# Graph attention layer on 8 cores: the first stage reordered on ScalarE, TensorE, VectorE and GpSimd

## The edit

On ScalarE, the second low part is copied ahead of pair 5, the third ahead of pair 6; the third high part stays behind pair 6. On TensorE, 18 matmuls on a tile of zeros run at the start, 4 more in each step of the loop of turns and dots, and a few between the low parts; their results go to a bank nobody reads. `spread_s(0)` comes ahead of all low parts, and four low parts use four banks instead of two. On GpSimd the first adjacency load is issued ahead of the fourth batch of `norm_scalars`, not behind it. On VectorE, `set_s_steep(0)` and `set_s_lo(0)` move to the front, and the masks and dot products of the first stage change places.

```diff
+    H_HI_ACT = [0, 1, 2]
+    LO_BANKS = [4, 5, 2, 3, 4, 5]
+        filler = gated[:, 0, 0, :]
...
 # GpSimd
-            for n in range(4):
+            for n in range(3):
                 norm_scalars(n)
             load_adj(0, 0)
+            norm_scalars(3)
             load_adj(0, 1)
             norm_scalars(4)
...
 # ScalarE
             take_s_row(0)
             low_part_of_h(0)
             open_pair(0, 4)
+            low_part_of_h(1)
             open_pair(0, 5)
-            low_part_of_h(1)
+            low_part_of_h(2)
             open_pair(0, 6)
             high_part_of_h(2)
-            low_part_of_h(2)
             low_part_of_h(3)
...
 # VectorE
+            nc.vector.memset(filler, 0.0).then_inc(filler_ready, 1)
             for k in range(K):
                 norm_stats(k)
             sum_dot(8, 0)
             sum_dot(9, 0)
+            set_s_steep(0)
+            set_s_lo(0)
+            sum_dot(10, 0)
             make_masks(0, 0)
             open_pair(0, 0)
             open_pair(0, 1)
             search(0, 1)
-            sum_dot(10, 0)
             sum_dot(11, 0)
             make_masks(0, 1)
             open_pair(0, 2)
             search(0, 2)
-            set_s_steep(0)
             sum_dot(12, 0)
-            set_s_lo(0)
-            sum_dot(13, 0)
-            make_masks(0, 2)
             open_pair(0, 3)
             search(0, 3)
+            make_masks(0, 2)
+            sum_dot(13, 0)
             sum_dot(14, 0)
             sum_dot(15, 0)
             make_masks(0, 3)
...
 # TensorE
+                    pe.wait_ge(h_lo_by_act, 4)      # in multiply, u == 0
...
+            def fill(count):
+                for _ in range(count):
+                    nc.tensor.matmul(acc_rest[:, :], ident_h[:, 0, :], filler, start=True, stop=True)
+
             pe.wait_ge(consts_ready, CONSTS)
+            pe.wait_ge(filler_ready, 1)
+            fill(18)
             spread_first_rows()
             pe.wait_ge(columns_loaded, 16)
             for k in range(len(TURNED) + 1):
                 if k < len(TURNED):
                     turn_h(k)
+                if k == 0:
+                    pe.wait_ge(spread_taken, 1)
                 if k > 0:
                     sum_dots(k - 1)
-            sum_h_lo(0)
+                fill(4)
             spread_s(0)
-            for m in range(1, 4):
+            for m in range(4):
                 sum_h_lo(m)
+                fill(2)
+            fill(4)
             pe.wait_ge(searched, 5)
-            keep_clock(3)
+            keep_clock(5)
             turn_best(0)
             keep_clock(4)
             spread_gate(0)
```

More of the change, by code:

```diff
@@ L48, in gnn_layer @@
     DVE_OPENS_0 = [0, 1, 2, 3, 7]
+    H_HI_ACT = [0, 1, 2]
+    H_HI_CAST = [3, 4, 5, 6, 7]
+    TURNED_BEHIND = {2 * k + 1: (k,) for k in range(8)}
+    LO_BANKS = [4, 5, 2, 3, 4, 5]
     PE_LO = [0, 1, 2, 3, 4, 5]
@@ L66, in gnn_layer @@
     SUM_S_AT = {1: (), 2: (K, K + 1, K + 1, K + 2), 3: (2 * K, 2 * K + 1, 2 * K + 2, 2 * K + 2)}
-    H_HI_ORDER = [0, 1, 2]
-    H_HI_CAST = [3, 4, 5, 6, 7]
     H_LO_AT = {1: 4, 2: 5, 3: 6, 5: 7}
@@ L168, in gnn_layer @@
         h_hi_cast = {k: sem(f"h_hi_cast{k}") for k in H_HI_CAST}
+        filler_ready = sem("filler_ready")
         h_lo_by_dve = sem("h_lo_by_dve")
@@ L386, in low_part_of_h @@
                 act.wait_ge(h_lo_summed, m + 1)
-                nc.scalar.activation(h_lo[:, PE_LO[m], 0:H], acc[BANKS - 2 + m % 2][:, 0:H], ACT.Copy).then_inc(h_lo_by_act, 1)
+                nc.scalar.activation(h_lo[:, PE_LO[m], 0:H], acc[LO_BANKS[m]][:, 0:H], ACT.Copy).then_inc(h_lo_by_act, 1)
             def open_pair(b, k):
@@ L467, in _ @@
                     nc.scalar.activation(bias_steep[:, :], turn_ps[:, 0, 0:1], ACT.Copy, scale=STEEP).then_inc(spread_taken, 1)
[L468 to L471, removed]
+                for k in TURNED_BEHIND.get(t, ()):
+                    take_turned(k)
+                    if k > 0:
+                        take_dots(k - 1)
             high_part_of_h(0)
@@ L882, in sum_h_lo @@
                 t = PE_LO[m]
-                pe.wait_ge(h_hi_ready, H_HI_ORDER.index(t // 2) + 1)
+                pe.wait_ge(h_hi_ready, H_HI_ACT.index(t // 2) + 1)
                 if m == 0:
@@ L886, in sum_h_lo @@
                     pe.wait_ge(turned_dots_ready, len(TURNED))
[L887 to L890, removed]
+                if LO_BANKS[m] in LO_BANKS[:m]:
+                    pe.wait_ge(h_lo_by_act, LO_BANKS.index(LO_BANKS[m]) + 1)
+                nc.tensor.matmul(acc[LO_BANKS[m]][:, 0:H], ident_f[:, :], h_full[:, t, :], start=True, stop=False)
+                nc.tensor.matmul(acc[LO_BANKS[m]][:, 0:H], minus_ident[:, :], h_hi[:, t, 0:H], start=False,
                                  stop=True).then_inc(h_lo_summed, 1)
             def keep_clock(count):
-                pe.wait_ge(h_hi_ready, H_HI_ORDER.index(0) + 1)
+                pe.wait_ge(h_hi_ready, H_HI_ACT.index(0) + 1)
                 for _ in range(count):
@@ L922, in _ @@
             spread_gate(0)
-            sum_h_lo(4)
-            sum_h_lo(5)
+            for m in range(4, 6):
+                sum_h_lo(m)
             keep_clock(4)
```

## The program it belongs to

```python
# x: (8, 2048, 512) f32, adj: (8, 2048, 2048) 0/1, w_src, w_dst: (512,)
h = jnp.maximum(layernorm(x), 0.0)
s_src = jnp.einsum('bnh,h->bn', h, w_src)
s_dst = jnp.einsum('bnh,h->bn', h, w_dst)
scores = leaky_relu(s_src[:, :, None] + s_dst[:, None, :] + attn_b[0], 0.2)
scores = jnp.where(adj + eye == 0, -jnp.inf, scores)
out = x + jnp.einsum('bij,bjh->bih', softmax(scores, axis=-1), h)
```

## Where the time went without the edit

| what | value |
|---|---|
| time, median of 3 runs | 226.03 us (225.99 to 226.26) |
| the profiled execution's own time | 226.51 us |
| its span, slowest of 8 cores | 224.7 us (cores: 222.1 to 224.7) |
| PE / DVE / ACT / POOL busy | 208.4 (93%) / 168.3 (75%) / 138.6 (62%) / 38.4 (17%) us |
| granted TensorE clock, by core | 0.997 to 1.000 |
| first product in PE (L827) starts at | 48.69 us |

### Its profile

One profiled execution on the slowest core, in us unless ns is written; L12 is line 12 of the kernel. 1 busy time (PEld: TensorE's weight loads), 2 busy tenths in 40 slices (PEclk: granted clock), 3 DMA queues, 4 the chain that ended last, 5 costly groups with the idle time before them and its releaser, 6 DMA issues.

```text
span 224.7 us, 4508 instructions; the slowest of 8 cores (222.1 to 224.7 us)
## 1 busy us (share of the span) xinstructions
PE 208.4 (93%) x1729; PEld 122.7 (55%) x1729; DVE 168.3 (75%) x302; ACT 138.6 (62%) x206; POOL 38.4 (17%) x65
## 2 busy tenths in 40 slices
PE   1399998779999999999999999999999999999993
PEld 1099974335555555555555555555655555555551
DVE  0759994899999989999995589999638696552005
ACT  3196967678999666696975477799416275441000
POOL 2474960080000009100000510000006000000000
PEclk9999999999999999999999999999999999999999
DMA  6969999999991007989910297200006941000005
GB/s 119 290 253 191 141 187 228 186 174 197 187 172 23 1 3 98 169 142 197 211 32 3 41 165 170 93 3 0 0 3 94 173 138 67 3 0 3 0 0 187
DMA packets 14265, 24.41 MB, mean 109 GB/s; under 512 B 1059, under 2 KB 7971, under 8 KB 14244
## 3 DMA queue, kind: packets, MB, share of 16 engines
q0 software_dynamic: 9472, 15.47, 44.1%
q1 hardware_dynamic: 4624, 8.65, 12.4%
q10 hardware_dynamic: 148, 0.01, 0.0%
HBM read 21.24 MB, written 4.19 MB: 113 GB/s over the span
## 4 chain that ended last, share of the span: by engine, by line
PE 81%; DVE 8%; ACT 3%; DMA 3%; issue 3%; DVEq 0%; POOL 0%; ACTq 0%; POOLq 0%
PE acc L829 20%; PE acc L828 20%; PE acc L827 20%; PE acc L876 6%; PE acc L867 3%; PE acc_rest L840 3%; PE acc_rest L844 3%; DMA x_sb<-in_x 3%; PE acc_rest L842 3%; DVE score L642 2%; ACT open_d L396 1%; DVE prob_lo L649 1%; PE acc L889 1%; DVE best L570 1%; DVE stats L512 1%
## 5 line engine op out<-in xcount | busy, mean ns | idle before, releaser
L827 PE MATMUL acc<-h_hi,prob_hi 128*128 128x460 f16 x256 | 91.3, 357 | 1.1 <-DVE prob_lo L649 1.1
L829 PE MATMUL acc<-h_hi,prob_lo 128*128 128x460 f16 x256 | 91.4, 357 | 0.0
L828 PE MATMUL acc<-h_lo,prob_hi 128*128 128x460 f16 x256 | 91.4, 357 | 0.0
L436 ACT ACTIVATE prob<-score,dots 128x512 f32<-128x512 f32 x64 | 43.4, 715 | 21.3 <-DVE score L642 21.2
L656 DVE SCALAR_TENSOR_TENSOR prob_lo<-prob,prob_hi 128x1024 f16<-128x1024 f32 x30 | 36.7, 1223 | 11.8 <-ACT prob_hi L451 11.5
L451 ACT ACTIVATE prob_hi<-prob 128x1024 f16<-128x1024 f32 x30 | 31.7, 1057 | 16.8 <-PE acc L829 14.7
L829 PEld LDWEIGHTS acc<-h_hi,prob_lo 128*128 128x128 f16 x256 | 24.8, 97 | 25.0
L827 PEld LDWEIGHTS acc<-h_hi,prob_hi 128*128 128x128 f16 x256 | 24.7, 97 | 20.3 <-DVE prob_lo L649 1.6
L317 POOL DMA_DIRECT2D mask<-gate_row x11 | 14.4, 1795 | 121.5 <-ACT gate_row L425 121.5
L828 PEld LDWEIGHTS acc<-h_lo,prob_hi 128*128 128x128 f16 x256 | 24.8, 97 | 18.6
L642 DVE SCALAR_TENSOR_TENSOR score<-s_row,d_steep,mask 128x512 f32<-128x512 f32 x44 | 31.1, 749 | 0.0
(11 more groups left out here) (73 smaller groups left out, 203.5 us busy)
## 6 DMA issues: line engine op xcount, KB each, us to landing
mask<-in_adj POOLq DMA_DIRECT2D x16, 512.0 KB, 18.1
mask<-gate_row POOLq DMA_DIRECT2D x11, 512.0 KB, 8.8
x_sb<-in_x SPq DMA_DIRECT2D x8, 512.0 KB, 11.2
out<-x_sb SPq DMA_DIRECT2D x16, 256.0 KB, 3.0
h_hi<-h_full POOLq DMA_DIRECT2D x5, 256.0 KB, 11.4
w_src_b<-in_w_src SPq DMA_DIRECT2D x1, 256.0 KB, 5.7
score<-in_w_dst ACTq DMA_DIRECT2D x1, 2.0 KB
score<-in_b ACTq DMA_DIRECT2D x1, 0.0 KB
```

The source lines that it names most:

```text
L436: nc.scalar.activation(prob[:, q % 2, half, :], score[:, q % 2, half, :], ACT.Exp, bias=dots[:, j, 0:1]).then_inc(prob_ready, 1)
L827: nc.tensor.matmul(out_main, p_hi, hi[:, 0:MAIN], start=start, stop=False)
L828: nc.tensor.matmul(out_main, p_hi, lo[:, 0:MAIN], start=False, stop=False)
L829: last = nc.tensor.matmul(out_main, p_lo, hi[:, 0:MAIN], start=False, stop=stop)
```

## Timing with the edit

New time over old: 0.9876, so faster.

The kernel took 0.9876 of the time before (95% interval 0.9844 to 0.9907): 226.01 us became about 223.2 us, with single executions at 222.85 and 223.63 us. In two of the four executions one or two cores ran 225.5 to 231.3 us at a lower granted clock, which made 229.22 and 233.06 us; the ratio leaves them out, and experiments 4 to 6 come back to such cores.

What follows compares the result with a forecast made beforehand. Bound by a chain, not a busy engine: TensorE's dots, ScalarE's row of s and pairs, VectorE's searches, the fold. 2.56 less 0.6, plus 0.6, less 0.3, about 2.2 us, gives 223.8 us (222.0 to 226.3 us).

Steps and rivals of the forecast that it cites:

- what the fold gains would reach the end nearly whole: Behind the fold, gate, scores and products follow in order and products keep TensorE busy, so its gain reaches the end.
- the row of s ahead of the low parts would remove 2.56 us: ScalarE's 2.56 us wait behind a slow low part goes; it can take the row at about 32.7 us.
- the filler would bring 0.6 us, out of the waits for dots: If filler brings TensorE to the fast speed, ScalarE's waits for dots shrink; 0.6 us of gain counted.
- some 1 us: Size the prediction gave ScalarE's waits for TensorE's dots, which the fast speed would shrink.
- normalising tile 8 waits for GpSimd's scalars at 21.0 us: Before the last dots: this wait remains even at the fast speed, so little is won before 21.0 us.
- The two speeds: TensorE, granted clock 1.00 throughout: same pair of f32 matmuls takes 2.04 us at 31.9 us, 1.10 us at 39.4 us.
- one more low part ahead of the last opened pair would cost 0.6 us: Ahead of pair 6: one more low part precedes it, costing about 0.6 us against the gain.
- VectorE's list would end the fold near 40 us: VectorE's list, masks later, ends the fold near 40 us, not 42.5 us, allowing about 2.5 us of gain at most.
- the earlier adjacency load would cost 0.3 us in contention with x: Adjacency load competes earlier with x, whose fifth pair VectorE already awaits for 2.34 us; cost put at 0.3 us.
- the time would be slower, near 230 us, if the filler did not hold the fast speed: Four matmuls per step lengthen a full TensorE loop, dots end several microseconds later; about 230 us; slower by over 0.2%: 0.14.
- the sum's 2.2 us: Total predicted gain: 2.56 less 0.6, plus 0.6 of the waits for dots, less 0.3, about 2.2 us.

Runs made afterwards that it cites:

- experiments 4 to 6: Changed kernel with first low part ahead of the row of s again: 1.0058; unchanged, rerun: 224.22 to 232.83 us; with 26 start fillers for 18: 0.9919.

## Looking back

### Why the prediction was right, and which of its steps failed

The prediction gave 223.8 us with 222.0 to 226.3 us and a chance of 0.79 of faster; the ratio of 0.9876 makes about 223.2 us, 2.8 us less, inside the range.

Some words used below: a turn is TensorE's transpose of one tile of h, a step is one pass of its loop (a turn, a tile's dots, and after the change four fillers), the last dots are ScalarE's last copy of the results of that loop, the row of s is ScalarE's copy of the row scores that TensorE spreads behind the loop, opened pairs are the masked values that ScalarE makes for VectorE's search, the fold is VectorE's last step of the search for the largest neighbour, and undisturbed cores are those whose granted clock over the whole execution was 0.995 or more.

The main cause is TensorE's speed in the loop of turns and dots. The change adds matmuls on zeros, 18 at the start and 4 per step, and with them a turn takes 0.60 us instead of 1.09 us and a tile's dots 0.95 us instead of 1.71 us, so that a step is 0.35 us shorter with its filler in it and the last dots of the slowest core end at 28.97 us instead of 31.75 us. With every reordering kept and the filler left out, the kernel took 226.19 us, ratio 1.000 (0.9987 to 1.0014): no gain. Part of what the fold won there was lost again behind it, where without filler the granted clock fell; on undisturbed cores the reorderings alone gave 0.3 us (223.0 us). With the filler left out of the loop alone, nothing was lost behind the fold, and the kernel took 226.19 us as well. With the filler alone in the kernel before, undisturbed cores took 220.4 us, against 223.3 us before and 220.65 us with the whole change. On one core (core 3) of that kernel the last dots ended at 28.86 instead of 30.81 us; VectorE, which had waited 1.82, 0.53 and 0.49 us for opened pairs, waited for none, and the fold ended at 38.79 instead of 41.52 us. The gain holds only while all cores keep the fast speed, as the last point says.

Point by point:

- That what the fold gains would reach the end nearly whole: held. The first product started 3.66 us earlier on the slowest core (48.69 to 45.03 us), and from there to the end it took 176.0 and 176.1 us.
- That the row of s ahead of the low parts would remove 2.56 us: this step failed. The wait was there, and the reordering removes it, but it was not what ended last. With the first low part put back ahead of the row of s and the filler kept, the row came 1.5 us later, on two cores whose last dots ended alike, and the fold only 0.5 us; undisturbed cores took 0.4 us more. With the reorderings and no filler, the row of s moved 2.7 us nearer to the last dots on one core, ScalarE then stood 1.51 us for the slow low part behind it, and the fold came only 0.6 us nearer.
- That the filler would bring 0.6 us, out of the waits for dots: this term was mis-sized. The filler was worth 2.9 us on undisturbed cores (223.3 to 220.4 us). The waits themselves were larger than the "some 1 us" taken for them: on the slowest core before they add up to 2.13 us, 1.36 us of it behind 21.0 us. The reason given, that normalising tile 8 waits for GpSimd's scalars at 21.0 us so that little is won before, was wrong: in the kernel before, the last dots ended 21.3 to 22.2 us after the first pair's scalars on every core, so TensorE's loop, at 2.46 us a step, paced the stage and ScalarE with it, and the wait for the scalars added 0.85 us at most. The two speeds had been read from the low parts (2.04 and 1.10 us) and not carried over to the loop, which was the larger share of the chain.
- That one more low part ahead of the last opened pair would cost 0.6 us: about right. Such a copy takes 0.48 to 0.58 us on the chain of the changed kernel.
- That VectorE's list would end the fold near 40 us and so allow 2.5 us of gain at most: this bound failed. The fold's end moved 3.66 us on the slowest core, from 42.46 to 38.80 us, and 2.9 us on the mean of the eight cores. In the kernel before, VectorE waited 2.33, 0.53 and 0.48 us for opened pairs on the slowest core; an estimate without these waits ends the same list at 39.1 us.
- That the earlier adjacency load would cost 0.3 us in contention with x: not seen. The fifth pair of x was there when VectorE came to it at 13.59 us on the slowest core, and on all eight cores no wait for x later than 12 us was over 0.86 us, against up to 2.34 us before. What the place of the load does alone is not shown.
- That the time would be slower, near 230 us, if the filler did not hold the fast speed: this happens, on single cores. In four further executions of the changed kernel 7 of 32 cores had a clock under 0.985, with spans of 224.6 us or more; on the profiled one a step took 4.08 us while the clock was 0.50. Of its eight executions in all, four took 228.29 to 233.06 us, and the median of 227.45 us is above the time before. With 26 fillers at the start instead of 18, none of 32 fell under 0.985 and the ratio was 0.9919 (0.9899 to 0.9938), though one of those four executions took 228.22 us.

The errors nearly cancelled, and that the number came out close is luck: of the sum's 2.2 us, 2.56 less 0.6 us were to come from the order, and the measured 2.8 us came from the filler.

The Trainium skill, "TensorE: Matmul & The Clock Gate", Part 1 (The HAM clock gate), describes two speeds, 1.2 and 2.4 GHz, of which the slow one is the default until activity releases it. The trace agrees on the ratio: the granted clock was 0.50 in the loop with no filler in it and 1.00 with filler in it, and a turn took 1.09 us beside 0.60 us.

### What to carry to other kernels

Before an order is changed, compare the duration of the same instruction in the stage and in the steady part; where it is double, cheap matmuls in the gaps and between the small instructions can be worth more than any reordering, and the loop between them needs the filler too: with filler at the start and behind the loop but not in it the kernel took 226.19 us. Read a chain from what moves with what across the cores: last dots that always end 21.3 to 22.2 us after the first scalars name the pacing engine, where a single row of waits does not. Filler is a bet on every core: one that loses the speed pays for its fillers at half speed (1.87 us for the four of a step, not 1.02 us), and the slowest core is the time. So look at all executions, not only at the best ones.

### What the runs showed of the hardware

- A busy engine is not a fast one. TensorE was recorded as busy for 7.00 of 7 us between 24 and 31 us before the change, with transposes and matmuls of two columns, and a turn took 1.09 us throughout; with filler at the start but not in the loop, on the slowest core, the same stretch was as busy, a turn took the same 1.09 us, and the granted clock was 0.50.
- The granted clock of the kernel before reads 1.00 in all those stretches although its turns take the same 1.09 us as those at a recorded 0.50. It fell in the records only where the level had been reached first (1.00, 0.66, 0.50 with filler at the start). Durations, not this column, show the slow start.
- The fast speed can go quickly, and the idle time just before does not tell when: with 18 fillers at the start and four per step, one core idled 1.39 and 0.47 us around the first turn and its next turn took 1.06 us; another idled 1.29 and 0.47 us and its next turn took 0.60 us. With 26 fillers at the start a core idled 0.43 and 0.47 us and its next turn took 1.06 us.
